# Sinkhorn chains of a fused transformer block: which engine makes which chain's products

## The chip, the cores and the metric

One Trainium2 chip, and one of its cores. The metric is the device time of one execution of the whole kernel in microseconds (us), all inputs and outputs in the chip's memory.

## The reference

Input x has 128 sequences of 64 tokens with 1024 channels. Two rounds are added to x: a low-rank adapter, chosen per sequence, feeds an attention with sigmoid weights; a second adapter feeds a branch whose mixing weights come from a Sinkhorn iteration. That iteration is the part that the change touches. Each token has a 4x4 matrix of logits, and 50 times its rows and then its columns are normalised in the log domain:

```
Z = logits / tau
def step(u, v):
    u = -logsumexp(Z + v[..., None, :], axis=-1)
    v = -logsumexp(Z + u[..., :, None], axis=-2)
    return u, v            # 50 times
H_res = exp(Z + u[..., :, None] + v[..., None, :])
```

The result H_res mixes the four streams of 256 channels: `x_mixed = einsum('btij,btjc->btic', H_res, x_streams)`.

## The kernel before

**Stages and slots.** The 64 pairs of sequences go in 16 groups of four pairs. A first pass (A) takes groups 0 to 15 through adapter, attention and logits; a second pass (C) takes them through the mixing matrices, adds x and stores. Every group of pass A is a slot 0 to 15, every group of pass C a slot 16 to 31. Each engine runs one program, in the order in which it is written, and meets the others by semaphores.

**The four chains.** The Sinkhorn iteration runs for 16 pairs at a time, in chain 0, 1, 2 or 3 (`NCHAIN`, 4 groups each). A chain is a row of 106 ticks, m = 0 to 105, spread over the slots at 10.1 ticks in a slot (`rounds`, lines 64 to 71): chain c begins half way through slot 4c+4 and ends with slot 4c+14. Ticks 4 to 52 and 55 to 102, 97 in a chain, have the same body: a product of the 4x4 matrices with the latest potentials (`k_weigh`), a sum over four (`k_add` on VectorE, line 1094), the logarithm and the reciprocal by an exponential on ScalarE (lines 788 and 792), which gives the next potentials. So a tick waits for the tick before it. The other ticks set a chain up and end it, with one to four VectorE instructions each. A slot has 12 points in pass A and 8 in pass C; between them stand the slot's other instructions. At a point every chain has no tick, one or two; ticks of several chains that are made together form a round, with the older chain first: on VectorE all products of the round (that are VectorE's) and then all sums, on ScalarE logarithm and exponential of one chain after the other, on GpSimd the products that are its own.

**Who makes the product.** VectorE does (line 1087), unless `on_pool` (lines 74 to 76) gives the tick to GpSimd (line 1313): in slots 12 to 15 chain 2, in slots 16 to 19 chain 3, so the youngest of three. That is 62 of 388 products. GpSimd reads potentials in SBUF (`uv[c]`); VectorE reads them where `PLACE` puts them (`uv_at`), in a PSUM bank mostly: chain 0 bank 1, chain 1 bank 6 in pass A, and banks 3 and 2 in pass C. Bank 6 is also one of those into which pass C's matmuls go, so TensorE waits for chain 1's last product from it before the first of them (`BORROWED`, `last_weighed`).

**What else stands in the queues.** GpSimd in a slot of pass A: three spreads of gathered rows into block-diagonal form (lines 1274, 1285, 1296, after points 0, 3 and 4), half of the causal mask (line 1305, after point 6, behind ScalarE's exponential of the same half), and three gathers by indirect DMA (line 1265, after points 7, 8 and 9; left out in the last two or three groups). In a slot of pass C: four `spread_u2` for the next group (line 1400, ahead of points 0, 1, 4 and 5) and `attn_rows` for the group after that, a product (line 1387) and a gather (line 1392), ahead of point 7. VectorE in pass A: two `minus` (line 1017, after points 5 and 6), the `split` of the next group after the second of them, logits after point 7, the other half of the mask (line 1027, after point 8), `diag_o` (after point 9) and `u2` at the end; in pass C one `add` of 128x512 to x ahead of each of the 8 points (line 1246).

Of the kernel before, what the change touches and what calls it, by code (L numbers as in the profile page):

```python
# [38 lines left out]
NGRP = NPAIR // 4  # L39
# [8 lines left out]
NCHAIN = NPAIR // CP  # L48
# [23 lines left out]


def on_pool(slot, c, m):
    return (12 <= slot < 20 and c == slot // 4 - 1
            and (4 <= m <= 52 or 55 <= m < 103))


def uv_bank(slot, c):
    if slot < NGRP:  # L80
        return (1, 6, None, None)[c]
    if c == 3 and slot < 20 or c == 2 and slot == NGRP:
        return None
    return (None, 3, 2, 3)[c]


def uv_places():
    place = {}
    for slot in range(2 * NGRP):
        pts = A_PTS if slot < NGRP else C_PTS  # L90
        for k in range(pts):
            for turn in rounds(slot, k, pts):
                for c, m in turn:
                    if m == 3 or 4 <= m < 52:
                        place[c, m - 3] = uv_bank(slot, c)
                    elif m == 54 or 55 <= m < 103:
                        place[c, m - 4] = uv_bank(slot, c)
    return place


PLACE = uv_places()
BORROWED = ((1, 6),)


def last_in(c, bank):
    return max(n for n in range(2 * HALF) if PLACE.get((c, n)) == bank)


def weighed(n):
    return n if n < HALF else n - 1  # L110


def program(nc, io):
    with ExitStack() as ctx:
# [299 lines left out]
        def _(pe):  # L414
# [251 lines left out]
            def last_weighed():  # L666
                for c, bank in BORROWED:
                    pe.wait_ge(k_w[c], weighed(last_in(c, bank) + 1))
# [245 lines left out]
        def _(dve):  # L914
# [181 lines left out]
            def tick_first(slot, c, m):  # L1096
# [31 lines left out]
                elif 4 <= m < 52:  # L1128
                    if m == 4:
                        dve.wait_ge(k_a[c], 4)  # L1130
                    if not on_pool(slot, c, m):
                        k_weigh(c, m - 3, (m - 4) % 2 == 1)
                elif m == 52:
                    if not on_pool(slot, c, m):
                        k_weigh(c, HALF - 1, False)
                elif m == 53:
                    dve.wait_ge(k_v[c], 13)
                    dve.wait_ge(k_ln[c], HALF)
                    dve.tensor_tensor(z4(c), z4(c),
                                      bc(lcol[c].rearrange("p (t j) -> p t j", j=4), 2,  # L1140
                                         [P, CP, 4, 4]), ALU.subtract).then_inc(k_v[c], 1)
                elif m == 54:
                    dve.wait_ge(k_uv[c], HALF)
                    dve.tensor_reduce(s4(c), kr[c].rearrange("p (t i j) -> p t i j", i=4, j=4),
                                      AX, ALU.add).then_inc(k_sum[c], 1)
                elif 55 <= m < 103:
                    if not on_pool(slot, c, m):
                        k_weigh(c, m - 4, (m - 55) % 2 == 1)
                elif m == 103:
                    dve.wait_ge(k_uv[c], 2 * HALF - 1)  # L1150
                    dve.tensor_tensor(t4(c), kr[c].rearrange("p (t i j) -> p t i j", i=4, j=4),
                                      bc(uv_at(c, 2 * HALF - 2).rearrange("p (t i) -> p t i", i=4), 3,
                                         [P, CP, 4, 4]), ALU.mult).then_inc(k_v[c], 1)
                elif m == 104:
                    dve.wait_ge(k_v[c], 16)
                    dve.reciprocal(s4(c), d4(c)).then_inc(k_v[c], 1)
                elif m == 105:
                    dd = d_all[:, p0:p0 + CP, :].rearrange("p t (n w j) -> p t n w j", n=4, w=2)
                    dve.wait_ge(k_v[c], 12)
                    dve.tensor_tensor(dd[:, :, :, 1, :],  # L1160
                                      bc(hp[c][:, :, 4:8], 3, [P, CP, 4, 4]),
                                      bc(hp[c][:, :, 0:4], 2, [P, CP, 4, 4]), ALU.mult
                                      ).then_inc(d_ok[c], 1)
# [329 lines left out]
```

## Time and profile before

| what | value |
|---|---|
| time, median of 3 runs | 698.91 us (698.18 to 704.31) |
| the profiled execution, its own time | 698.44 us |
| its span in the profile | 696.6 us |
| VectorE busy | 462.6 us (66%) |
| ScalarE busy | 327.5 us (47%) |
| GpSimd busy | 241.1 us (35%) |
| TensorE matmuls | 504.5 us (72%) |

Times in rows are microseconds from the start of the span, mean times of one instruction are nanoseconds. DVE is VectorE, ACT ScalarE, POOL GpSimd, PE TensorE, SP the engine that issues most DMAs. L1087 is line 1087 of the kernel. `zone` is the SBUF memory of the chains, `ps` is PSUM. What stands behind a timeline row in brackets, and behind the bar of a group, is the idle time of the engine before it and what ended that. In a row of windows, each engine has its busy time and (x instructions); behind them come the granted TensorE clock, the DMA share and GB/s.

### The profile page before, as it was taken

How to read it: one execution, taken by the hardware profiler on the slowest of the kernel's cores; microseconds unless marked ns; L12 is line 12 of the kernel's file. 1: busy time of each engine (PE TensorE's matmuls, PEld its weight loads, DVE VectorE, ACT ScalarE, POOL GpSimd, SP SyncE). 2: the span in 40 equal slices, each digit the busy share in tenths (PEclk: the TensorE clock that was granted, in tenths of full speed). 3: DMA queues.
4: the chain of work that ended last, by engine and by line, in shares of the span. 5: the costliest groups of instructions: out<-in, count | busy, mean ns of one | idle time of the engine just before them, and what ended most of it. 6: DMA issues, size and time to landing. Idle time of an engine off the chain costs nothing.

```text
span 696.6 us, 14500 instructions
## 1 busy us (share of the span) xinstructions
PE 504.5 (72%) x5004; PEld 349.1 (50%) x5004; DVE 462.6 (66%) x1156; ACT 327.5 (47%) x1120; POOL 241.1 (35%) x275
## 2 busy tenths in 40 slices
PE   3669558687697755774551676577878889989996
PEld 3558446566575544553431443344544555556553
DVE  5201214477768878888897288898898898983332
ACT  0041314366665667667767245555454544431110
POOL 0110364612432330333434622444623134434330
PEclk9898759967967778867855597788879799999999
DMA  8998767876956476441190126368678789999997
GB/s 259 369 384 282 219 194 226 286 239 205 292 177 172 152 246 199 122 134 28 53 340 4 62 91 241 115 219 279 242 268 290 250 302 338 369 409 393 398 402 290
DMA packets 91932, 166.16 MB, mean 239 GB/s; under 512 B 12277, under 2 KB 62210, under 8 KB 90770
## 3 DMA queue, kind: packets, MB, share of 16 engines
q1 hardware_dynamic: 86706, 146.67, 61.2%
q0 software_dynamic: 3872, 9.80, 4.2%
q10 hardware_dynamic: 1280, 8.75, 3.1%
q8 instruction: 40, 0.66, 0.4%
q14 instruction: 34, 0.28, 0.1%
HBM read 124.62 MB, written 44.76 MB: 243 GB/s over the span
## 4 chain that ended last, share of the span: by engine, by line
DVE 41%; PE 16%; SPq 13%; ACT 12%; issue 8%; POOL 5%; DMA 4%; DVEq 0%; POOLq 0%; ACTq 0%
DVE zone L1087 14%; DVE zone L1094 11%; SPq L310 7%; DVE xt L1246 7%; ACT zone L788 5%; PE ps L646 4%; ACT ps L792 4%; DMA cbuf<-tab_t 3%; POOL zone L1313 2%; PE ps L654 2%; SPq L372 2%; DVE prob L1017 2%; PE ps L565 2%; PE ps L489 2%; PE ps L555 2%
## 5 line engine op out<-in xcount | busy, mean ns | idle before, releaser
L788 ACT ACTIVATE zone<-zone 128x64 f32<-128x64 f32 x396 | 99.2, 250 | 171.1 <-DVE zone L1094 170.4
L646 PE MATMUL ps<-cbuf 128*64 128x256 f32 x1024 | 144.2, 426 | 39.5 <-ACT cbuf L902 17.2
L1094 DVE TENSOR_REDUCE zone<-zone 128x64 f32<-128x256 f32 x388 | 151.7, 415 | 24.3 <-POOL zone L1313 18.5
L1087 DVE TENSOR_TENSOR zone<-zone,ps 128x256 f32<-128x256 f32 x314 | 126.4, 417 | 46.3 <-ACT ps L792 45.7
L646 PEld LDWEIGHTS ps<-cbuf 128*64 128x64 f32 x1024 | 76.1, 151 | 94.2 <-issue 49.5
L1246 DVE TENSOR_TENSOR xt<-xt,ps 128x512 f32<-128x512 f32 x128 | 85.3, 680 | 44.4 <-PE ps L654 42.4
L1400 POOL TENSOR_TENSOR ubuf<-d_all,u_all 128x512 f32<-128x512 f32 x64 | 66.6, 1060 | 63.4 <-PE ps L624 53.5
L509 PE MATMUL ps<-xt,bt 128*32 128x128 f32 x2048 | 79.3, 319 | 12.0 <-DMA bt<-in_bx 10.8
L509 PEld LDWEIGHTS ps<-xt,bt 128*32 128x32 f32 x2048 | 67.9, 149 | 19.1 <-DMA bt<-in_bx 11.5
L792 ACT ACTIVATE ps<-zone 128x64 f32<-128x64 f32 x318 | 72.4, 228 | 10.0
L1305 POOL TENSOR_TENSOR prob<-prob,con 128x512 f32<-128x512 f32 x16 | 20.3, 1270 | 163.2 <-ACT prob L772 163.2
L654 PE MATMUL ps<-av,obd 32*128 32x256 f32 x512 | 75.5, 414 | 0.0
L1313 POOL TENSOR_TENSOR zone<-zone 128x256 f32<-128x256 f32 x62 | 39.9, 643 | 90.8 <-ACT zone L792 90.1
L902 ACT ACTIVATE cbuf<-ps 128x512 f32<-128x512 f32 x64 | 36.5, 584 | 56.2 <-PE ps L624 56.2
L654 PEld LDWEIGHTS ps<-av,obd 32*128 32x128 f32 x512 | 45.6, 192 | 30.8 <-issue 27.3
L624 PE MATMUL ps<-con,ubuf 128*128 128x128 f32 x256 | 41.6, 308 | 13.1 <-POOL ubuf L1400 13.1
L624 PEld LDWEIGHTS ps<-con,ubuf 128*128 128x128 f32 x256 | 30.8, 154 | 26.8 <-POOL ubuf L1400 13.9
L1017 DVE SCALAR_TENSOR_TENSOR prob<-ps,soft 128x512 f32<-128x512 f32 x32 | 21.4, 683 | 34.1 <-ACT soft L766 34.1
L489 PE MATMUL ps<-ubuf,cbuf 128*128 128x256 f32 x128 | 41.2, 478 | 0.0
L1387 POOL TENSOR_TENSOR obd<-o_all,con 128x512 f32<-128x512 f32 x16 | 17.0, 1065 | 55.6 <-PE ps L654 54.1
L519 PE MATMUL ps<-con,btc 128*128 128x128 f32 x16 | 6.1, 382 | 39.6 <-DVE xb L1006 39.6
L565 PE MATMUL ps<-cbd,obd 128*128 128x64 f32 x128 | 24.2, 352 | 12.3 <-DVE obd L1033 5.2
(130 smaller groups left out, 617.8 us busy)
## 6 DMA issues: line engine op xcount, KB each, us to landing
xt<-in_x SPq DMA_DIRECT2D x32, 1024.0 KB, 6.1
xt<-in_xrow SPq DMA_DIRECT2D x32, 1024.0 KB, 8.2
out<-xt SPq DMA_DIRECT2D x32, 1024.0 KB, 6.1
bt<-in_bx SPq DMA_DIRECT2D x256, 64.0 KB
cbuf<-tab_t SPq DMA_DIRECT2D x128, 128.0 KB, 4.3
zone<-in_b2g ACTq DMA_DIRECT2D x2, 2048.0 KB, 8.2
cbuf<-in_a2c ACTq DMA_DIRECT2D x4, 1024.0 KB, 23.7
tab_t<-av SPq DMA_DIRECT2D x8, 512.0 KB
```

The costliest lines, as they stand in the source:

```text
L489: mm = pe.matmul(ps[:, 3, (j - j0) * HD:(j - j0 + 1) * HD], a2_tab[:, c * D + g * P:c * D + (g + 1) * P], wbr[:, k * HD:(k + 1) * HD], sta ...
L509: mm = pe.matmul(ps[32 * j:32 * j + 32, 0, w * P:(w + 1) * P], bt[:, u, w, 32 * j:32 * j + 32, c], xt[:, u, j, c * P:(c + 1) * P], start=( ...
L624: mm = pe.transpose(ps[:, j % 2, h * P:(h + 1) * P], ubuf[:, j % 2, h * P:(h + 1) * P], ident)
L646: pe.matmul(ps[64 * q:64 * q + 64, 4 + j, h * HD:(h + 1) * HD], ut[:, u, j, n * P + 64 * q:n * P + 64 * q + 64], t2[:, u, 2 * j + q, :], s ...
L654: mm = pe.matmul(ps[:, 4 + j, h * HD:(h + 1) * HD], obd[rows, u, n * P:(n + 1) * P], av[rows, u, n * HD:(n + 1) * HD], start=False, stop=T ...
L788: act.activation((lrow if row else lcol)[c], small[c], ACT.Ln).then_inc(k_ln[c], 1)
L792: act.activation(uv_at(c, n), (lrow if row else lcol)[c], ACT.Exp, scale=-1.0).then_inc(k_uv[c], 1)
L1087: dve.tensor_tensor(t4(c), (kr if row else kc)[c] .rearrange("p (t i j) -> p t i j", i=4, j=4), bc(uv_at(c, n - 1).rearrange("p (t j) -> p ...
L1094: dve.tensor_reduce(s4(c), t4(c), AX, ALU.add).then_inc(k_sum[c], 1)
L1246: dve.tensor_tensor(v, v, ps[:, 4 + j, :], ALU.add).then_inc(f_ok[j], 1)
L1313: pool.tensor_tensor(st[c].rearrange("p (t i j) -> p t i j", i=4, j=4), (kr if row else kc)[c] .rearrange("p (t i j) -> p t i j", i=4, j=4 ...
L1400: pool.tensor_tensor(ubuf[:, b, :].rearrange("p (k r j) -> p k r j", r=R, j=H), bc(d_all[:, pair, :].rearrange("p (k j) -> p k j", j=H), 2 ...
```

## The change

`on_pool` now gives to GpSimd the products of every chain that is alive except the oldest one; a chain counts as alive in slots 4c+4 to 4c+15. `uv_bank` puts the potentials of a chain whose product is GpSimd's into SBUF, and those of the oldest into PSUM, and `BORROWED` is empty, so that TensorE waits for no chain ahead of pass C's matmuls.

```diff
 def on_pool(slot, c, m):
-    return (12 <= slot < 20 and c == slot // 4 - 1
-            and (4 <= m <= 52 or 55 <= m < 103))
+    alive = [n for n in range(NCHAIN) if 0 <= slot - 4 * n - 4 < 12]
+    return (c in alive[1:] and (4 <= m <= 52 or 55 <= m < 103))


 def uv_bank(slot, c):
-    if slot < NGRP:
-        return (1, 6, None, None)[c]
-    if c == 3 and slot < 20 or c == 2 and slot == NGRP:
+    if on_pool(slot, c, 4) or c == 2 and slot == NGRP:
         return None
-    return (None, 3, 2, 3)[c]
+    return (1, 6, 7, None)[c] if slot < NGRP else (None, 3, 2, 3)[c]

 PLACE = uv_places()
-BORROWED = ((1, 6),)
+BORROWED = ()
```

## Rows read from the trace of the kernel before

**Rows 1.** The chain of work that ended last: share of the span by line.

```profile
DVE zone L1087 14%; DVE zone L1094 11%; SPq L310 7%; DVE xt L1246 7%; ACT zone L788 5%; PE ps L646 4%; ACT ps L792 4%; DMA cbuf<-tab_t 3%; POOL zone L1313 2%; PE ps L654 2%; SPq L372 2%; DVE prob L1017 2%; PE ps L565 2%; PE ps L489 2%; PE ps L555 2%
```

**Rows 2.** Groups by line and shape: busy us, mean ns of one | idle before.

```profile
L1094 DVE TENSOR_REDUCE zone<-zone 128x64 f32<-128x256 f32 x388 | 151.7, 415 | 24.3 <-POOL zone L1313 18.5 <-ACT zone L798 0.6
...
L1087 DVE TENSOR_TENSOR zone<-zone,ps 128x256 f32<-128x256 f32 x314 | 126.4, 417 | 46.3 <-ACT ps L792 45.7
...
L1313 POOL TENSOR_TENSOR zone<-zone 128x256 f32<-128x256 f32 x62 | 39.9, 643 | 90.8 <-ACT zone L792 90.1
...
L1265 POOL DMA_INDIRECT m_g<-tab_m,idx x16 | 16.3, 1017 | 8.7 <-DMA tab_m<-av 6.2 <-issue 0.5 <-POOL mbd L1274 0.3
```

**Rows 3.** Windows of slots 11, 14, 15, 19, 20, 22, 23: from:to length, PE PEld DVE ACT POOL.

```profile
264.93:286.51 21.58, 14.13 (x174) 10.88 (x170) 18.22 (x53) 15.27 (x55) 6.57 (x7) 0.84 0.56 176
...
339.80:364.20 24.40, 11.00 (x102) 7.71 (x102) 22.68 (x66) 17.71 (x70) 9.14 (x14) 0.64 0.77 265
364.20:384.80 20.60, 4.80 (x21) 3.09 (x21) 15.13 (x40) 14.15 (x50) 8.59 (x13) 0.50 0.05 19
...
479.40:500.50 21.10, 17.95 (x116) 10.52 (x116) 16.52 (x40) 11.46 (x45) 12.48 (x18) 0.84 0.68 244
500.50:521.90 21.40, 16.63 (x102) 9.75 (x102) 19.38 (x49) 10.97 (x45) 7.16 (x8) 0.81 0.80 279
...
543.10:565.10 22.00, 19.41 (x128) 11.92 (x126) 19.96 (x52) 10.67 (x42) 4.54 (x5) 0.82 0.77 272
565.10:579.60 14.50, 12.84 (x104) 8.12 (x104) 12.99 (x29) 6.90 (x24) 7.72 (x8) 1.00 0.97 343
```

**Rows 4.** Timeline, one tick of a chain alone, product on VectorE.

```profile
566.52 0.42 DVE L1087 TENSOR_TENSOR zone<-zone,ps 128x256 f32<-128x256 f32 x1
...
566.98 0.42 DVE L1094 TENSOR_REDUCE zone<-zone 128x64 f32<-128x256 f32 x1
...
567.43 0.26 ACT L788 ACTIVATE zone<-zone 128x64 f32<-128x64 f32 x1 [0.94 <-DVE zone L1094]
...
567.98 0.42 DVE L1087 TENSOR_TENSOR zone<-zone,ps 128x256 f32<-128x256 f32 x1 [0.58 <-ACT ps L792]
```

**Rows 5.** Timeline, one tick of a chain whose product is GpSimd's.

```profile
486.04 0.64 POOL L1313 TENSOR_TENSOR zone<-zone 128x256 f32<-128x256 f32 x1 [2.27 <-ACT zone L792]
486.71 0.42 DVE L1094 TENSOR_REDUCE zone<-zone 128x64 f32<-128x256 f32 x1 [1.44 <-POOL zone L1313]
...
487.79 0.64 POOL L1313 TENSOR_TENSOR zone<-zone 128x256 f32<-128x256 f32 x1 [1.11 <-ACT zone L792]
```

**Rows 6.** Timeline of VectorE, two products of one round back to back.

```profile
268.16 0.75 DVE L1087 TENSOR_TENSOR zone<-zone,ps 128x256 f32<-128x256 f32 x2 [0.58 <-ACT ps L792]
```

**Rows 7.** Timeline of GpSimd at the end of slot 19: `attn_rows` between two products.

```profile
496.08 0.64 POOL L1313 TENSOR_TENSOR zone<-zone 128x256 f32<-128x256 f32 x1 [2.28 <-ACT zone L792]
496.68 1.04 POOL L1387 TENSOR_TENSOR obd<-o_all,con 128x512 f32<-128x512 f32 x1
497.86 0.97 POOL L1392 DMA_INDIRECT av<-tab_av,idx  x1
498.85 0.65 POOL L1313 TENSOR_TENSOR zone<-zone 128x256 f32<-128x256 f32 x1
```

**Rows 8.** Timeline of GpSimd at the start of slot 23.

```profile
564.64 4.10 POOL L1400 TENSOR_TENSOR ubuf<-d_all,u_all 128x512 f32<-128x512 f32 x4 [5.92 <-DVE d_all L1204]
```

**Rows 9.** Timeline of GpSimd in slot 15: the mask between two products.

```profile
376.61 1.27 POOL L1305 TENSOR_TENSOR prob<-prob,con 128x512 f32<-128x512 f32 x1 [1.70 <-ACT prob L772]
377.83 0.64 POOL L1313 TENSOR_TENSOR zone<-zone 128x256 f32<-128x256 f32 x1
```

**Rows 10.** Single lines: L1087 with both inputs in SBUF, and L1116 (min/median/max ns).

```profile
L1087 DVE TENSOR_TENSOR zone<-zone x12: 418/422/1104, 385.1 to 500.8; 128x256 f32<-128x256 f32 x12
...
L1116 DVE TENSOR_TENSOR zone<-zone x4: 425/426/2391, 139.6 to 416.5; 128x256 f32<-128x256 f32 x4
```

**Rows 11.** The chain that ended last, in order of time: slot 26, behind the chains.

```profile
612.99 7.57 DMA cbuf<-tab_t
```

## The prediction

> **What bounds the kernel now.** I read the chain that ended last first. On it stand the chains' product and sum on VectorE (L1087, L1094) with 25% of the span, their logarithm and reciprocal on ScalarE with 9%, and the adds of pass C with 7% [rows 1]. So the Sinkhorn chains set the time from slot 5 to slot 26, and the question is whether VectorE's work or the round trip of a tick does. The windows answer by slot [rows 3]. Slot 23 has one chain: 14.5 us for ten ticks, VectorE busy 13.0. One tick in it takes from product to product 567.98 - 566.52 = 1.46 us [rows 4], and ten make 14.6: the round trip is the bound, and the adds lie in its gaps. Slot 14 has three chains, 24.4 us with VectorE busy 22.7 (93%): there VectorE looks like the bound. Slots 11, 15, 19, 20 and 22 have two chains and take 20.6 to 22.0 with VectorE busy 15.1 to 20.0. Two of them (15 and 19) have one chain's products on GpSimd already, and are only 0.3 to 1.4 us shorter than 20, 11 and 22, with VectorE 1.7 to 4.8 us less busy. That is the first warning: VectorE's time is not what these slots wait for.
>
> **What is moved.** I counted ticks by the kernel's own schedule: 62 products are GpSimd's now, 207 after, so 145 move. Slots 9 to 12, 14 to 16, 18 to 20, 22 and 23 lose ten each on VectorE, 13, 17 and 21 eight, 8 one. VectorE loses 145 x 0.417 = 60 us of busy time, and GpSimd gains 145 x 0.643 = 93 us [rows 2]; 0.33 us is what a product costs VectorE where two stand back to back (0.75 - 0.42) [rows 6]. A tick of a GpSimd chain takes 487.79 - 486.04 = 1.75 us, 0.29 more than VectorE's [rows 4, 5]. After a product GpSimd is free for 1.75 - 0.60 = 1.15 us, as its next instruction starts 0.60 after the product [rows 5, 7]; with two products in a round it is free for 0.55.
>
> The Trainium skill (GPSIMD Engine Reference, section Engine selection) sends elementwise work with two inputs to VectorE, since GpSimd takes about twice as long. Here the rows have 643 against 417 ns, 1.54 times, as the wait and start of an instruction are in both. At twice, a lone tick would be an estimated 1.94 us and slot 23 an estimated 1.9 us worse than below; the rows decide.
>
> **Slot 23: +4.5 us.** Chain 3 is alone, but chain 2 still counts as alive, so its ten products go to GpSimd: 10 x 0.29 = 2.9. GpSimd's first `spread_u2` starts at 564.64, when chain 2 has ended, and takes 1.03 (a quarter of 4.10); the product comes behind it at 565.7, where the slot's first product stands at 565.1 now: 0.6 [rows 3, 8]. The other three spreads fit into the 1.15. `attn_rows` ahead of point 7 does not: in slot 19 it made 498.85 - 496.08 = 2.77 of a tick of 1.75, so 1.0 [rows 7, 8]. Ends: 2.9, if all of GpSimd's other work hides, and 7, if each of four spreads stands wholly on the path (2.9 + 4 x 1.03).
>
> **Slot 19: +3.2 us.** Both chains become GpSimd's. Four ticks of each take five rounds (both, both, one, both, the other). By hand: three steps of one chain at 1.75, 0.60 to the other's product, its step of 1.75, 0.60 back, 8.2 us; the slot now takes 21.1/10.1 x 4 = 8.4 [rows 3]. So the rounds cost what they cost now. But GpSimd's own work now stands ahead of both chains: four spreads of 1.03 with 0.55 free make 2.0 (1.9 and their starts), `attn_rows` 2.2 - 0.55 = 1.6, less 0.4 for two that fall beside lone rounds. Ends: 0 (the loop alone) and 6.3 (all of it on the path).
>
> **Slot 15: +2.5 us.** Again both chains are GpSimd's, as chain 0 counts as alive after its last tick. GpSimd stands still for 1.70 us for ScalarE's exponential and then masks for 1.27 [rows 9]; less the 1.15 that is free anyway, a chain is held for 1.8. Now that holds chain 2 only, and chain 1 goes on. After, it holds both: 1.8, and the two lone rounds of chain 1 cost 0.29 each more, with some 0.1 for the spreads. u2 at the end of the slot is what pass C starts from, so nothing hides it. Ends: 0 and 4.
>
> **Slots 9 to 14: +1.9 us in all.** In 9 to 12 the younger of two chains moves. I wrote out slot 11 in order with the durations of rows 4 to 6: up to point 6 the new order is ahead by 0.2; then the mask and the three gathers (1.0 each [rows 2]) stand in the younger chain's way, and it ends 0.1 behind. That is 0.3 for four slots. In 13 and 14 two chains stand behind mask and gathers; the same writing out gives 0.8 each, though VectorE has ten products less. Ends for one slot: -3.3 (ten products at 0.33, if VectorE is the bound throughout) and +3 (three gathers on the path).
>
> **Slots 16 to 18: +1.4 us.** VectorE's adds gain room, but a second chain queues on GpSimd. Written out for slot 18, each point starts within 0.1 of where it does now until point 7, where `attn_rows` holds two chains: 0.9; I take 0.2 for slot 17 and 0.3 for slot 16. Ends for one slot as above: -3.3 and +2.2. **Slots 20 to 22: -1.0 us.** They take the form that slot 19 has now, 21.1 against 21.4 at the first and 22.0 at the last of them [rows 3]; ends -3 and +3.
>
> **Two inputs in SBUF: +1.5 us.** A VectorE product with both inputs in SBUF takes 0.42 alone, but up to 1.10 beside GpSimd; another such instruction took 2.39 [rows 10]. The twelve such products become three, one at each handover, which gives back up to 1.9. But the chains' other ticks and the masks have some fifty such instructions in slots 8 to 23, and GpSimd's busy time there goes up by half or more. If half of them meet a product and wait half of 0.64, that is 8 us of VectorE, of which I put a third on the path, less the part that is there now. Ends: -1.9 and +8. The Trainium skill (GPSIMD Engine Reference, section Specifications) says that GpSimd shares its SBUF interfaces with VectorE instructions that have two SBUF inputs; rows 10 agree, 2.39 against 0.43.
>
> **What goes away at nothing.** TensorE's wait for bank 6 ends long before its matmuls could start, so it gives 0: chain 1's last product from that bank is the first of slot 16, at 384.8 [rows 3], and the matmuls need two `attn_rows` and three spreads that GpSimd begins only then, 2 x 2.2 + 3 x 1.03 = 7.5 us; without that cover it would cost one product, 0.4. **What comes back: -1.0 us.** Behind the chains the DMA is the bound; its share is 0.97 in slot 23 already, and slot 26 ends in a wait for a transfer [rows 3, 11]. In slot 23's 4.5 us more the transfers can get ahead; of the 7.57 us of that transfer I take 1.0, nearer to nothing, since a slot's loads start only when the slot two before it has been stored. Ends 0 and -4.5.
>
> **The sum.** 4.5 + 3.2 + 2.5 + 1.9 + 1.4 - 1.0 + 1.5 - 1.0 = 13.0. On the profiled execution's 698.44 us (its span of 696.6 and 1.8 around it) that makes 711.4, 1.8% over the median of 698.91; the profiled execution is 0.1% under that median, so no correction is needed.
>
> **Rivals.** (A) VectorE is the bound of the slots with two and three chains, and its freed time counts. For it: 93% in slot 14. Against it: slots 15 and 19. If half of the 3.3 us counts in slots 9 to 14, 16 to 18 and 20 to 22, that is 12 x -1.65 = -20; with the +10.2 of slots 15, 19 and 23 and +0.5 for SBUF and DMA it ends near 689, faster. It decides from the point where a VectorE round with its adds and masks is longer than 1.75 us in more than half of the rounds. Chance 0.12. (B) The losses are real, but slots 9 to 14 and 16 to 18 each win 1 us, as GpSimd takes its own work into the stalls that the pass has anyway; their +3.3 becomes -9, and 711.4 - 12.3 makes 699, no change. For it: GpSimd is idle 90 us ahead of its 62 products now [rows 2]. Chance 0.22. (C) Two-input instructions and GpSimd block each other at every tick, and all end at their upper price: 711 + 7 for SBUF, and 4 more for slots 15 and 19, makes 722. For it: one instruction at 2.39. Against it: GpSimd's 62 products, many of them beside VectorE at work, have a mean of 643, and VectorE's 388 sums one of 415 [rows 2]. Chance 0.12. That the change does not do what it says I rule out: the schedule fixes each product's engine. The forecast keeps 0.54.
>
> **Numbers.** The range takes in (C) and (B), with 2 us below (B)'s time, and leaves out (A): 697 to 724. About 1% is what a measurement of this kernel can tell from no change. Faster by over that: most of (A), 0.09. Within it: the rest of (A), most of (B) and a little of the forecast, 0.22. Slower: 0.69.
>
> **What would show it.** Right: slot 23 at about 19 us with ticks of 1.75; slots 15 and 19 at 23 to 24; slots 9 to 14 within 1.5 us of now each, with VectorE idle more, and behind it sums waiting for L1313; VectorE's busy time 55 to 60 us less. Wrong: slots 13, 14, 17 and 18 shorter by 2 us or more (then VectorE was the bound), slot 23 still near 14.6, or VectorE's two-input instructions with means far over 0.5 us (then (C)).

## The result, and the profile after

The kernel with the change takes 714.78 us, median of 4 runs (710.91 to 717.92), beside 699.62 us for the kernel before on the same chip (698.18 to 704.31). The ratio is 1.0197 with a 95% interval of 1.0155 to 1.0240: slower by 2.0%, some 13.8 us (0.0197 x 699.62). The profiled execution took 714.78 us with a span of 713.0, 16.3 more than the one before. In the new kernel's line numbers the product is L1085 on VectorE and L1311 on GpSimd, the sum L1092, the add of pass C L1244.

The page of the kernel after: busy time, share of the span and number of instructions of each engine, and then the chain that ended last, by engine and by line (this answers to [rows 1]).

```profile
PE 512.5 (72%) x5004; PEld 355.5 (50%) x5004; DVE 422.7 (59%) x1011; ACT 331.9 (47%) x1120; POOL 331.6 (47%) x420
...
DVE 30%; POOL 18%; ACT 14%; PE 14%; SPq 12%; issue 9%; DMA 3%; DVEq 0%; POOLq 0%; ACTq 0%
POOL zone L1311 11%; DVE zone L1092 10%; SPq L308 7%; DVE zone L1085 6%; DVE xt L1244 5%; ACT zone L786 5%; PE ps L644 4%; ACT zone L790 3%; PE ps L652 2%; ACT ps L790 2%; DMA cbuf<-tab_t 2%; PE ps L563 2%; POOL ubuf L1398 2%; PE ps L507 1%; SPq L291 1%
```

GpSimd's product, 2% of the chain before, is its first line now with 11%, and VectorE's product has gone from 14% to 6%. VectorE is 39.9 us less busy (462.6 before), GpSimd 90.5 us more (241.1), and the kernel is longer all the same: the path lost work on the engine that was busier and gained it on the other.

The groups of the kernel after by line and shape, columns as in [rows 2]:

```profile
L1092 DVE TENSOR_REDUCE zone<-zone 128x64 f32<-128x256 f32 x388 | 158.2, 418 | 106.1 <-POOL zone L1311 97.2
L1311 POOL TENSOR_TENSOR zone<-zone 128x256 f32<-128x256 f32 x207 | 132.3, 648 | 133.7 <-ACT zone L790 131.5
...
L1085 DVE TENSOR_TENSOR zone<-zone,ps 128x256 f32<-128x256 f32 x178 | 74.1, 416 | 20.7 <-ACT ps L790 19.9
```

207 products are GpSimd's, at 648 ns each, where 62 had a mean of 643. VectorE now stands idle for 97.2 us ahead of its sums until a GpSimd product has ended; that was 18.5 [rows 2]. The time that VectorE was freed of has turned into this wait.

The windows of the kernel after, slots 11, 14, 15, 19, 20, 22 and 23, columns as in [rows 3]:

```profile
266.12:287.85 21.73, 14.50 (x190) 11.25 (x183) 15.69 (x44) 15.34 (x55) 12.66 (x17) 0.84 0.58 174
341.59:367.22 25.63, 10.95 (x102) 7.71 (x102) 20.60 (x55) 18.01 (x69) 15.89 (x25) 0.61 0.76 266
367.22:391.27 24.05, 4.84 (x22) 3.09 (x21) 12.05 (x31) 15.10 (x52) 15.06 (x23) 0.50 0.00 2
484.60:509.03 24.43, 15.96 (x102) 9.35 (x104) 13.06 (x30) 12.08 (x45) 18.30 (x27) 0.83 0.59 218
509.03:530.02 20.99, 16.01 (x114) 9.67 (x112) 16.56 (x40) 11.50 (x45) 12.55 (x17) 0.91 0.72 267
552.13:574.59 22.46, 18.68 (x126) 11.03 (x122) 17.81 (x41) 10.97 (x42) 12.54 (x16) 0.80 0.74 255
574.59:593.07 18.48, 15.40 (x118) 9.51 (x118) 8.95 (x18) 7.07 (x24) 12.48 (x18) 0.96 0.80 302
```

Slots 15, 19 and 23, where all products of the chains have become GpSimd's, grew by 3.3 to 4.0 us, while VectorE's busy time in each of them fell by 3 to 4. Slots 11 and 22 stayed within 0.5 of [rows 3], slot 14 grew by 1.2, slot 20 shrank by 0.4. Below, a slot is measured on VectorE's timeline between two instructions that every slot has: in pass A from one slot's copy to `u_all` to the next slot's, in pass C from a slot's first add to the next slot's. For the three slots that gives +3.0, +3.4 and +4.5; the kernels of the experiments are measured in the same way.

| slots | before, us | after minus before |
|---|---|---|
| 4 to 7 | 69.8 | +0.2 |
| 8 | 23.0 | -1.7 |
| 9 to 14 | 144.9 | +2.2 |
| 15, and the step from 15 to 16 | 35.3 | +3.5 |
| 16 to 18 | 79.5 | -1.8 |
| 19 | 21.0 | +3.4 |
| 20 to 22 | 64.6 | +0.4 |
| 23 | 14.5 | +4.5 |
| 24 to 26 | 44.7 | +0.8 |

These make +11.5. The rest of the 16.3 lies outside of the chains: +2.7 in slots 0 to 3 and +2.1 behind slot 26. No chain has a product in slots 0 to 3, and their end varied from 124.8 to 130.8 us over the seven kernels of the experiments (126.4 before, 129.1 after), so these 2.7 us are no part of the effect. A single profiled execution carries such a difference, and the ratio, over several runs of both kernels, is the better total.

GpSimd's timeline in the kernel after, slot 23; this answers to [rows 5, 7]:

```profile
576.34 0.64 POOL L1311 TENSOR_TENSOR zone<-zone 128x256 f32<-128x256 f32 x1
578.09 0.64 POOL L1311 TENSOR_TENSOR zone<-zone 128x256 f32<-128x256 f32 x1 [1.11 <-ACT zone L790]
579.84 0.64 POOL L1311 TENSOR_TENSOR zone<-zone 128x256 f32<-128x256 f32 x1 [1.11 <-ACT zone L790]
...
588.58 0.64 POOL L1311 TENSOR_TENSOR zone<-zone 128x256 f32<-128x256 f32 x1 [1.11 <-ACT zone L790]
589.18 1.04 POOL L1385 TENSOR_TENSOR obd<-o_all,con 128x512 f32<-128x512 f32 x1
590.36 0.97 POOL L1390 DMA_INDIRECT av<-tab_av,idx  x1
591.36 0.65 POOL L1311 TENSOR_TENSOR zone<-zone 128x256 f32<-128x256 f32 x1
```

The ticks stand 1.75 us apart, where the same chain ran at 1.46 [rows 4], and GpSimd waits 1.11 us for ScalarE ahead of each: nothing is short of an engine's time here. The last tick takes 591.36 - 588.58 = 2.78 us, because `attn_rows` (a product and a gather) stands in GpSimd's queue between two products of the chain.

GpSimd's timeline in the kernel after, slot 15, answers to [rows 9]:

```profile
377.55 1.38 POOL L1311 TENSOR_TENSOR zone<-zone 128x256 f32<-128x256 f32 x2 [0.37 <-ACT zone L790]
380.56 1.26 POOL L1303 TENSOR_TENSOR prob<-prob,con 128x512 f32<-128x512 f32 x1 [1.63 <-ACT prob L770]
381.78 0.64 POOL L1311 TENSOR_TENSOR zone<-zone 128x256 f32<-128x256 f32 x1
```

Two products stand back to back, one of each chain, then GpSimd waits 1.63 us for ScalarE's exponential and masks for 1.26. Both chains stand behind that now, where one went on with VectorE before.

### The profile page after: what moved, and what is told of

It is laid out like the page before. It is cut to its first block, busy times and chain, and to the rows that moved or that the text cites. A ratio compares the mean times of both kernels' runs of the same rounds, so it can differ in the third digit from the quotient of the medians.

```text
span 713.0 us, 14500 instructions
## 1 busy us (share of the span) xinstructions
PE 512.5 (72%) x5004; PEld 355.5 (50%) x5004; DVE 422.7 (59%) x1011; ACT 331.9 (47%) x1120; POOL 331.6 (47%) x420
## 4 chain that ended last, share of the span: by engine, by line
DVE 30%; POOL 18%; ACT 14%; PE 14%; SPq 12%; issue 9%; DMA 3%; DVEq 0%; POOLq 0%; ACTq 0%
POOL zone L1311 11%; DVE zone L1092 10%; SPq L308 7%; DVE zone L1085 6%; DVE xt L1244 5%; ACT zone L786 5%; PE ps L644 4%; ACT zone L790 3%; PE ps L652 2%; ACT ps L790 2%; DMA cbuf<-tab_t 2%; PE ps L563 2%; POOL ubuf L1398 2%; PE ps L507 1%; SPq L291 1%
## 5 line engine op out<-in xcount | busy, mean ns | idle before, releaser
L1092 DVE TENSOR_REDUCE zone<-zone 128x64 f32<-128x256 f32 x388 | 158.2, 418 | 106.1 <-POOL zone L1311 97.2
L1311 POOL TENSOR_TENSOR zone<-zone 128x256 f32<-128x256 f32 x207 | 132.3, 648 | 133.7 <-ACT zone L790 131.5
L786 ACT ACTIVATE zone<-zone 128x64 f32<-128x64 f32 x396 | 99.9, 252 | 181.9 <-DVE zone L1092 179.9
L1244 DVE TENSOR_TENSOR xt<-xt,ps 128x512 f32<-128x512 f32 x128 | 85.2, 680 | 47.3 <-PE ps L652 42.1
L507 PE MATMUL ps<-xt,bt 128*32 128x128 f32 x2048 | 83.0, 331 | 10.1 <-DMA bt<-in_bx 10.1
L1085 DVE TENSOR_TENSOR zone<-zone,ps 128x256 f32<-128x256 f32 x178 | 74.1, 416 | 20.7 <-ACT ps L790 19.9
L507 PEld LDWEIGHTS ps<-xt,bt 128*32 128x32 f32 x2048 | 71.6, 153 | 17.3 <-DMA bt<-in_bx 10.8
L790 ACT ACTIVATE zone<-zone 128x64 f32<-128x64 f32 x210 | 53.8, 256 | 6.5
L790 ACT ACTIVATE ps<-zone 128x64 f32<-128x64 f32 x182 | 41.4, 228 | 5.7
L487 PE MATMUL ps<-ubuf,cbuf 128*128 128x256 f32 x128 | 39.0, 457 | 0.0
L563 PE MATMUL ps<-cbd,obd 128*128 128x64 f32 x128 | 27.6, 388 | 11.6 <-DVE obd L1031 5.8
L563 PEld LDWEIGHTS ps<-cbd,obd 128*128 128x128 f32 x128 | 25.2, 293 | 20.6 <-DVE obd L1031 13.3
```

What stands on the lines that cost most here:

```text
L507: mm = pe.matmul(ps[32 * j:32 * j + 32, 0, w * P:(w + 1) * P], bt[:, u, w, 32 * j:32 * j + 32, c], xt[:, u, j, c * P:(c + 1) * P], start=( ...
L563: pe.matmul(ps[:, 2, 256:320], obd[:, u, h * P:(h + 1) * P], cbd[:, u, h, :], start=(h == 0), stop=False)
L786: act.activation((lrow if row else lcol)[c], small[c], ACT.Ln).then_inc(k_ln[c], 1)
L790: act.activation(uv_at(c, n), (lrow if row else lcol)[c], ACT.Exp, scale=-1.0).then_inc(k_uv[c], 1)
L1085: dve.tensor_tensor(t4(c), (kr if row else kc)[c] .rearrange("p (t i j) -> p t i j", i=4, j=4), bc(uv_at(c, n - 1).rearrange("p (t j) -> p ...
L1092: dve.tensor_reduce(s4(c), t4(c), AX, ALU.add).then_inc(k_sum[c], 1)
```

## Experiments

The theory after the result: the loss is the longer round trip and GpSimd's own work in the three slots 15, 19 and 23; everywhere else the two engines' order hardly matters, as VectorE's time is not what the chains wait for. The rivals: the loss is spread over all slots (a second chain queues on GpSimd), or VectorE and GpSimd hold each other up at SBUF, or VectorE's freed time is worth much and hides a larger loss. All kernels here compute the full output.

**Without the three slots.** A chain counts as alive for one slot less, as it has no product in its twelfth. So in slots 15, 19 and 23 the chain that is then the oldest at work stays VectorE's: VectorE keeps the 30 products of these three slots, and the other 115 move as in the change.

```diff
-    alive = [n for n in range(NCHAIN) if 0 <= slot - 4 * n - 4 < 12]
+    alive = [n for n in range(NCHAIN) if 0 <= slot - 4 * n - 4 < 11]
...
-BORROWED = ()
+BORROWED = ((1, 6),)
```

The potentials of chain 1 lie in PSUM bank 6 again in slot 15, so TensorE's wait for that bank is back too.

> The change, but a chain counts as alive only to slot 4c+14, so slots 15, 19 and 23 keep the kernel before's assignment (in 15 and 19 the older chain of two on VectorE, in 23 the lone chain on VectorE). 30 of the 145 moved products go back. Theory (round trip and GpSimd's queue, in the slots where no VectorE chain is left): these three slots give back 3.0, 3.4 and 4.5 us, 714.8 becomes 704 us, ratio to before 1.006. Rival (every moved product costs about the same, whatever the slot): 30/145 of 15 us, 3 us, 712 us, ratio 1.017.

Measured: 700.04 us, ratio 0.998 (0.9949 to 1.0012). The slowdown is gone, more fully than was expected: in the total, 115 products on the other engine make no difference that can be measured. Slots 15, 19 and 23 stand at 0.0, +0.1 and +0.5 against before; slots 9 to 14 stand at +2.7 (+2.2 in the change) and slots 16 to 18 at -1.7 (-1.8).

**The three slots alone.** The kernel before, with those 30 products given to GpSimd and their potentials in SBUF.

```diff
+MOVED = [(15, 1), (19, 2), (23, 3)]
 def on_pool(slot, c, m):
-    return (12 <= slot < 20 and c == slot // 4 - 1
+    return ((12 <= slot < 20 and c == slot // 4 - 1 or (slot, c) in MOVED)
             and (4 <= m <= 52 or 55 <= m < 103))
...
```

> The kernel before, with only the 30 products of slots 15 (chain 1), 19 (chain 2) and 23 (chain 3) on GpSimd in addition. Theory: +10 to +11 us, about 710 us, ratio 1.015, of which slot 15 gets 3.0, slot 19 3.4 and slot 23 4.5 longer. Rival (all moved products alike): +3 us, 703 us, ratio 1.004.

Measured: 712.45 us, ratio 1.0185 (1.0125 to 1.0245). The 30 products bring the whole slowdown, +2.9, +3.4 and +4.5 in their slots, while slots 8, 13, 14, 16 to 18, 21 and 22 are where they were before (0.0 each). The two experiments are each other's complement, and the theory that the loss is spread falls.

**VectorE's time given back.** The kernel after, with a reduce of the same shape in VectorE's queue at the place of each of the 145 products that left it. The reduces read a constant and write to memory that nobody reads.

```diff
+            def stand_in(slot, c, m):
+                if on_pool(slot, c, m) and not was_on_pool(slot, c, m):
...
+                    dve.tensor_reduce(idle[:, :].rearrange("p (t i) -> p t i", i=4),
+                                      con[:, 0:256].rearrange("p (t i j) -> p t i j", i=4, j=4),
+                                      AX, ALU.add).then_inc(idle_ok, 1)
...
```

A stand-in does not wait for the chain's potentials, as the product did; it gives back VectorE's time and not the order of the products.

> The change, and at each of the 145 moved ticks VectorE makes an instruction of the same length (0.41 us, a sum over constants into a tile that nobody reads) where its product stood. VectorE's busy time goes up by 60 us, to about that of the kernel before. Theory (the time that VectorE was freed of lies in waits for the round trip): 0 to 6 us more than the change, 715 to 721 us. Rival A of the prediction (VectorE is the bound of the slots with two and three chains, its freed time counts by half or more): 25 us or more above the change, 740 us or more.

The group of the stand-ins in this kernel:

```profile
L1103 DVE TENSOR_REDUCE idle<-con 128x64 f32<-128x256 f32 x145 | 59.4, 410 | 0.6 <-ACT zone L802 0.6
```

Measured: 722.11 us, ratio 1.0316 (1.0256 to 1.0375), about 1 us above the expected range and far below the rival's 740. VectorE is busy for 458.7 us again (462.6 before), and its 59.4 us more cost 8 us (1.0316 - 1.0197, of some 700). Slots 4 to 26 of the two profiled executions give 8.8. So the time of VectorE that the change freed is worth about a seventh of itself. In slots 15, 19 and 23 it is worth nothing (within 0.1 of the change in each). By slots it is worth most in pass C: 16 to 18 go from -1.8 to +1.4 and 20 to 22 from +0.4 to +3.9, and the six slots from 9 to 14 together from +2.2 to +5.2. In these twelve slots the stand-ins cost 9.7 us. There the moved products come out even by a balance: with VectorE's time filled up they cost 10.5 us (5.2 + 1.4 + 3.9), and the freed time gives 9.7 of that back. So the theory's "hardly matters" was too strong, and the third rival, a gain that hides a larger loss, holds in these slots.

**All potentials in SBUF.** The kernel after, with the oldest chain's potentials in SBUF too, so that all of VectorE's products have both inputs there.

```diff
 def uv_bank(slot, c):
-    if on_pool(slot, c, 4) or c == 2 and slot == NGRP:
-        return None
-    return (1, 6, 7, None)[c] if slot < NGRP else (None, 3, 2, 3)[c]
+    return None
```

> The change, but the potentials of the oldest chain lie in SBUF too, so that all 181 of VectorE's products have two inputs in SBUF. Theory (such an instruction and a GpSimd one wait for each other): VectorE's products grow from a mean of 0.42 to 0.55 to 0.65 us and GpSimd's from 0.65 to 0.70, and the time by 10 to 30 us, 725 to 745 us. Rival (where the potentials lie does not matter beyond ScalarE's 0.03 us more per write): 715 to 719 us, VectorE's products stay at 0.42 us.

Measured: 737.47 us, ratio 1.0526 (1.0464 to 1.0588). The group of VectorE's products in this kernel, and then VectorE's and GpSimd's timelines at one of them, from the stretch in which one chain is left:

```profile
L1083 DVE TENSOR_TENSOR zone<-zone 128x256 f32<-128x256 f32 x181 | 99.0, 547 | 22.8 <-ACT zone L788 21.2
```

```profile
618.17 0.80 DVE L1083 TENSOR_TENSOR zone<-zone 128x256 f32<-128x256 f32 x1 [0.61 <-ACT zone L788]
619.01 0.42 DVE L1090 TENSOR_REDUCE zone<-zone 128x64 f32<-128x256 f32 x1
619.34 0.68 DVE L1242 TENSOR_TENSOR xt<-xt,ps 128x512 f32<-128x512 f32 x1
620.04 2.17 DVE L1083 TENSOR_TENSOR zone<-zone 128x256 f32<-128x256 f32 x1
...
617.65 1.04 POOL L1383 TENSOR_TENSOR obd<-o_all,con 128x512 f32<-128x512 f32 x1 [4.10 <-PE ps L650]
...
619.84 2.07 POOL L1396 TENSOR_TENSOR ubuf<-d_all,u_all 128x512 f32<-128x512 f32 x2
```

The product that begins at 620.04 ends at 622.21, 0.3 us after GpSimd's two spreads. The sum at 619.01 and the add from PSUM at 619.34 run at their usual 0.42 and 0.68, also beside GpSimd's gather. The product at 618.17 ends 0.3 us after GpSimd's own product in the same way. So it is the instruction with two inputs in SBUF that is held, and it is held until instructions of GpSimd's have ended, not for a share of its own length. All 39 products of this kernel that take over 0.5 us end 0.28 to 0.29 us after the end of an instruction of GpSimd's, but that need not be the last of a run. VectorE and GpSimd at 649.58:

```profile
649.58 1.10 DVE L1083 TENSOR_TENSOR zone<-zone 128x256 f32<-128x256 f32 x1
...
649.35 2.25 POOL L1396 TENSOR_TENSOR ubuf<-d_all,u_all 128x512 f32<-128x512 f32 x2 [5.58 <-PE ps L620]
```

This product ends at 650.68, 0.9 us ahead of the end of the two spreads, and they take 2.25 where they took 2.07 above: here it came in between, and GpSimd lost time. That is rival (C)'s mechanism at full size. The kernel costs 23 us over the change (1.0526 - 1.0197, of 700). Up to 5 of them can be ScalarE's, whose reciprocal takes 256 ns into SBUF and 228 into PSUM (182 writes); no run separates the two. The change avoids the holding since the potentials that VectorE still reads are in PSUM. By the rule that GpSimd's SBUF interfaces are shared with VectorE instructions that have two inputs there (the Trainium skill, GPSIMD Engine Reference, section Specifications), the trace agrees: 547 ns in the mean against 416 with one input in PSUM.

**`attn_rows` in two parts.** The kernel after, with the product of `attn_rows` ahead of point 6 and the gather ahead of point 7, so that each fits into GpSimd's idle 1.11.

```diff
...
-                        if n == 7 and g + 2 < NGRP:
+                        if n == 6 and g + 2 < NGRP:
                             attn_rows(g + 2)
+                        if n == 7 and g + 2 < NGRP:
+                            attn_gather(g + 2)
```

> The change, with GpSimd's product and its gather for the group after next (2.2 us in one piece ahead of point 7) taken apart: the product ahead of point 6, the gather ahead of point 7, 1.0 us each. Theory (what a GpSimd chain loses is what stands in one piece beyond the 1.15 us that its tick leaves free): slot 23 gets 1.0 us shorter (18.0), slot 19 0.6 to 1.0, slots 18 and 20 to 22 0.3 to 1.0 each, in all 3 to 5 us, 710 to 712 where the change has 714.8, and the lone ticks of slot 23 stay at 1.75 us. Rival (GpSimd's whole work in a slot counts, in whatever pieces): no change, 714 to 716 us.

GpSimd's timeline in this kernel, end of slot 23:

```profile
585.56 0.64 POOL L1311 TENSOR_TENSOR zone<-zone 128x256 f32<-128x256 f32 x1 [1.11 <-ACT zone L790]
586.16 1.04 POOL L1385 TENSOR_TENSOR obd<-o_all,con 128x512 f32<-128x512 f32 x1
587.31 0.64 POOL L1311 TENSOR_TENSOR zone<-zone 128x256 f32<-128x256 f32 x1
588.10 0.97 POOL L1393 DMA_INDIRECT av<-tab_av,idx  x1
589.09 0.65 POOL L1311 TENSOR_TENSOR zone<-zone 128x256 f32<-128x256 f32 x1
```

Measured: 708.8 us, ratio 1.0100 (1.0069 to 1.0130), half of the slowdown. The ticks are 1.75 and 1.78 where the last was 2.78, and slot 23 stands at +3.4 instead of +4.5; slots 18, 19, 20 and 22 gain 0.5 to 1.0 each as well, and slot 17 loses 0.4. What is left in slot 23 is the round trip itself (ten times 0.29) and the spread at its start.

**Both mends together, and a choice of slots.** One kernel has the shorter life of a chain and the split (the first edit, with `BORROWED` kept, and the one just above). The other starts from the kernel before, has the split, and gives to GpSimd, in addition, only the slots in which that had gained time in the kernels above, with the potentials in SBUF:

```diff
+MOVED = [(8, 1), (16, 2), (17, 2), (20, 3)]
 def on_pool(slot, c, m):
-    return (12 <= slot < 20 and c == slot // 4 - 1
+    return ((12 <= slot < 20 and c == slot // 4 - 1 or (slot, c) in MOVED)
             and (4 <= m <= 52 or 55 <= m < 103))
...
```

> The version whose slots 15, 19 and 23 keep the kernel before's assignment, with the same two pieces ahead of points 6 and 7. Theory: 1.0 us less in slot 19 and 0.3 to 1.0 in each of 18 and 20 to 22, in all 2.5 to 4.5 us under that version, ratio to before 0.991 to 0.995. Rival as for the last run: ratio 0.998 as without it.

> The kernel before, with only those slots' products moved that came out shorter in the change (chain 1's in slot 8, chain 2's in slots 16 and 17, chain 3's in slot 20) and the two pieces ahead of points 6 and 7. Theory (a slot's length follows from its own assignment): -1.7, -1.5, -1.2 and -0.4 for the moved ones and 0.5 to 1.0 for each of slots 18, 19 and 20 from the pieces, in all -6 to -7.5 us, ratio to before 0.989 to 0.992. Rival (the gains of slots 8, 16 and 17 are accidents of when things meet, and go when anything shifts): ratio 0.996 to 1.0.

Measured: 697.79 us, ratio 0.9957 (0.9926 to 0.9988), for the first, and 695.78 us, ratio 0.991 (0.9882 to 0.9938), for the second, which beats both kernels by a small but clear margin. The first lies just above its expected 0.991 to 0.995, and its total is not clear of the 0.998 without the split; by slots the split is seen (slot 19 at -0.9, where it was +0.1). In the second, slots 8, 16, 17 and 20 stand at -1.6, -1.5, -0.8 and -1.5 and slot 19 at -1.0, with 29 products moved instead of 145. The gains of slots 8, 16 and 17 stayed when other slots changed, so they are no accident of one order.

## Why the prediction came out as it did

The forecast of 711.4 us was slower by 1.8%; measured was 2.0%, inside the range and on the side that had the most chance. The three slots came as forecast, but that the total came so near is in part luck, as other steps missed and partly offset each other. Of its steps some held and some did not:

- **Slots 23, 19 and 15** (+4.5, +3.2, +2.5): measured +4.5, +3.4 and +3.0. The working held in its parts too: ticks of 1.75, one of 2.78 with `attn_rows`, and in slot 15 the mask holding both chains. In slot 19 the parts differ: `attn_rows` stood behind a round of one chain and made 2.77 us of its 1.75, so it cost 1.0 (the split gives that back), not the 1.6 charged, and the other 2.4 fell to the spreads and the rounds. The experiment with these slots alone shows that they are the cause of the slowdown, and the one without them that the other slots come out even.
- **Slots 9 to 14** (+1.9): +2.2 (13 and 14 at +0.2 and +1.3, for 0.8 each).
- **Slots 16 to 18** (+1.4): -1.8, a miss in sign. The step had said that the adds gain room but that a second chain in GpSimd's queue eats it up. Slot 18 came out at +1.0, near the 0.9 that `attn_rows` was charged with (the split gives 0.5 of it back); slots 16 and 17 gained 1.5 and 1.2. With the stand-ins they are back at 0.0 and -0.3, so here VectorE's time did count: the step mis-sized that gain, and rival (A)'s mechanism is real in these slots.
- **Slots 20 to 22** (-1.0): +0.4. Slot 20 gained 0.4; slot 21 lost 0.9, where two instructions of chain 2's end meet GpSimd. VectorE's and GpSimd's timelines of the kernel after, slot 21:

```profile
545.88 0.91 DVE L1185 TENSOR_TENSOR zone<-zone 128x256 f32<-128x256 f32 x1
...
547.64 1.37 DVE L1137 TENSOR_TENSOR zone<-zone 128x256 f32<-128x256 f32 x1
...
545.47 1.04 POOL L1385 TENSOR_TENSOR obd<-o_all,con 128x512 f32<-128x512 f32 x1
...
547.65 1.06 POOL L1398 TENSOR_TENSOR ubuf<-d_all,u_all 128x512 f32<-128x512 f32 x1
```

  In the kernel before, both took 0.42, as GpSimd had done its own work earlier. Slot 21 is longer by 0.9 too in the kernels without the three slots, with the split and with both mends, where both are held in the same way, and by 0.0 in the one with the three slots alone, where neither is. The step compared these slots with slot 19 and left out that they hold the end of a chain.
- **Two inputs in SBUF** (+1.5): mis-sized, as the meetings were counted as if they only became more. They moved. Slot 21's 0.9 is one, and the handover product in slot 24 took 1.24 us beside two spreads, in a slot that lost 0.8. But slot 8 gained 1.7, because there the change took a meeting away. The kernel before, slot 8, VectorE and then GpSimd; this is the 2.39 of [rows 10]:

```profile
210.41 2.39 DVE L1116 TENSOR_TENSOR zone<-zone 128x256 f32<-128x256 f32 x1
...
210.88 1.06 POOL L1274 TENSOR_TENSOR mbd<-m_g,con 128x512 f32<-128x512 f32 x1
211.89 0.61 POOL L1285 TENSOR_TENSOR cbd<-c_g,con 128x256 f32<-128x256 f32 x1
212.47 0.64 POOL L1296 TENSOR_TENSOR lbd<-lg_g,con 128x160 f32<-128x160 f32 x1
```

  The kernel after, the same place:

```profile
213.31 0.42 DVE L1114 TENSOR_TENSOR zone<-zone 128x256 f32<-128x256 f32 x1
...
218.44 0.64 POOL L1311 TENSOR_TENSOR zone<-zone 128x256 f32<-128x256 f32 x1 [4.68 <-ACT zone L790]
219.04 1.06 POOL L1272 TENSOR_TENSOR mbd<-m_g,con 128x512 f32<-128x512 f32 x1
```

  Before, GpSimd ran ahead into the spreads of slot 9 and held the setup of chain 1 for 2 us. After, its queue has a product of that chain ahead of these spreads, so it waits 4.68 us and cannot run ahead. Every kernel that moves that product gains 1.0 to 1.7 us in slot 8, the one with the stand-ins (1.6) among them, so it is not VectorE's freed time; the kernel that moves only slots 15, 19 and 23 stands at 0.0.
- **TensorE's wait for bank 6** (0): nothing is seen. The step from slot 15 to 16 grew by 0.5 in the change, without the wait, and by 0.7 with the three slots alone, which keeps it.
- **What comes back through the DMA** (-1.0): nothing is seen. Slots 25 and 26 are as long as before, and behind them the executions differ by more, in both directions.
- **VectorE's busy time**, expected to fall by 55 to 60 us, fell by 39.9. The step counted 0.417 us for each product, though one of two back to back takes 0.33 [rows 6], and it left out that the sums part too: they have 158.2 us for 151.7 [rows 2].

By these terms the sum of 13.0 stands beside 11.5 us in slots 4 to 26 and 13.8 by the ratio; the 3.2 us too much in 16 to 18, the 1.4 too little in 20 to 22, the 1.5 for two inputs that moved instead and the 1.0 from the DMA that never came partly offset each other. Rival (A) falls as a forecast, but half of its size is there: it put 20 us on twelve slots, and the stand-ins cost 9.7 in them (3.0 in 9 to 14, 3.2 in 16 to 18, 3.5 in 20 to 22). What it left out is that the moved products cost as much on GpSimd. Rival (B) wanted -9 us from slots 9 to 14 and 16 to 18; they gave +0.5. Rival (C) is a real mechanism, and is what the kernel would have met without the oldest chain's potentials in PSUM.

Open is why slots 0 to 3 and the stretch behind slot 26 vary by some us between executions; no experiment was made on that.

## What to carry to other kernels

When a serial chain of small instructions sets the time, ask what its round trip is on the other engine and what else stands in that engine's queue, and not which engine is busier: 59 us of VectorE's time were worth 8 us here. 30 products out of 145 made the whole net loss, and the other 115 cost about as much on GpSimd as they freed. A rule by age or position ("the oldest stays") should be held against the places where it leaves the chosen engine empty, as it did in three slots here. A better split is then found slot by slot, from the lengths of each slot under both rules.

## What the runs showed of the hardware

- A VectorE instruction with two inputs in SBUF that starts beside GpSimd's products on SBUF is held until one or two of these have ended, and ends some 0.3 us behind the end of one: 2.17 us over two (at 620.04, all potentials in SBUF), 1.24 at the end of two (slot 24), against 0.42 alone. The 2.39 of slot 8 covers two of three spreads: it ends at 212.80, and the second spread had ended at 212.50, while the third ran to 213.11. Products that read one input from PSUM are not held: of 178 the longest took 423 ns. In slot 4 a setup instruction is held in both kernels (2.20 us at 135.93 before, 2.39 at 140.59 after), so that slot shows no difference.
- A tick through GpSimd costs 0.29 us more than one through VectorE. By durations it would be 648 - 416 = 232 ns, so some 0.06 more is in the hand over to and from the engine; 0.03 of it is ScalarE's, whose reciprocal takes 256 ns into SBUF, where GpSimd reads it, and 228 into PSUM.
- An engine that waits more can make another one faster: GpSimd held back by 4.68 us took 2 us off an instruction on VectorE.
